# GpSimd's indirect transfers are paced to one tile behind TensorE, in place of three or four

### Which function is being tuned?

```python
logits = (x @ gate_w + gate_b) / TEMP
topk_vals, topk_idx = jax.lax.top_k(logits, TOP_K)      # TOP_K = 2 of E = 8
keep = jax.nn.one_hot(topk_idx, E, dtype=jnp.bool_).any(-2)
gate_probs = jax.nn.softmax(jnp.where(keep, logits, -jnp.inf), axis=-1)
h = jax.nn.gelu(jnp.einsum('bsd,edf->bsef', x, w1) + b1, approximate=False)
expert_out = jnp.einsum('bsef,efd->bsed', h, w2) + b2
out = jnp.einsum('bse,bsed->bsd', gate_probs, expert_out)
...
x = x + 0.5 * gelu_mixture(_layernorm(x))
x = x + state_space(_layernorm(x))
x = x + 0.5 * gelu_mixture(_layernorm(x))
x = x + 0.5 * swiglu_mixture(_layernorm(x))
x = x + rwkv(_layernorm(x))
x = x + 0.5 * swiglu_mixture(_layernorm(x))
```

### What does the change do?

In GpSimd's program of `mixture` the constant that is taken from the given tile of each stream becomes 1. It was 3 in a call whose first kind is gelu, and 4 in the one of swiglu alone. The calls of `keep_pace` inside `send` and `fetch` get their start from it, through `at_tile`; a count of zero or below is no wait.

```diff
             RATE = 2.5 if gelu else 3
-            BEHIND = 3 if gelu else 4
+            BEHIND = 1
             at_tile = lambda n, rate=RATE: (n - BEHIND, rate)
             send(1, after=at_tile(0))
```

### What did one profiled run look like?

The page is one execution under the profiler, slowest core; times in us unless marked ns, Lnnn a source line. Parts: engine busy times, 40 slices in busy tenths (PEclk is TensorE's granted clock), DMA queues, the critical chain, the costliest instruction groups (busy, mean ns, idle before and its releaser), DMA issues. The chain is left out here.

```text
span 1545.8 us, 27420 instructions
## 1 busy us (share of the span) xinstructions
PE 1086.2 (70%) x6835; PEld 910.1 (59%) x6836; DVE 880.7 (57%) x3115; ACT 593.8 (38%) x1746; POOL 744.1 (48%) x721
## 2 busy tenths in 40 slices
PE   3388898456548788787567865299798754768772
PEld 3388898333448788787566855134344344768662
DVE  5453557377844367464545633669969774445442
ACT  1154565466014464543223432252343311324341
POOL 3665357520265553564565443355555536562533
PEclk9898999688569999998778987599999956879895
DMA  8433344100012221322123322000000002222242
GB/s 255 156 99 101 87 129 119 49 1 0 6 62 83 72 85 52 86 78 67 55 81 87 95 78 64 24 0 1 1 0 0 0 14 70 88 77 85 78 118 60
DMA packets 146194, 102.94 MB, mean 67 GB/s; under 512 B 16324, under 2 KB 134934, under 8 KB 146070
## 3 DMA queue, kind: packets, MB, share of 16 engines
q1 hardware_dynamic: 70530, 39.35, 8.8%
q0 software_dynamic: 16384, 33.59, 7.0%
q10 hardware_dynamic: 59156, 28.57, 6.4%
HBM read 52.44 MB, written 49.02 MB: 66 GB/s over the span
## 5 line engine op out<-in xcount | busy, mean ns | idle before, releaser
L595 PE MATMUL gelu_hb<-gelu_xsT,gelu_weights 128*128 128x128 f32 x2208 | 324.8, 293 | 14.3 <-issue 14.2
L595 PEld LDWEIGHTS gelu_hb<-gelu_xsT,gelu_weights 128*128 128x128 f32 x2208 | 298.4, 209 | 16.0 <-issue 15.4
L695 ACT ACTIVATE gelu_hid<-gelu_hb,gelu_weights 128x128 f32<-128x128 f32 x736 | 208.9, 380 | 197.8 <-PE gelu_hb L595 97.9
L1247 POOL DMA_INDIRECT slots_x<-gelu_xn,gelu_index x192 | 191.7, 998 | 141.5 <-PE gelu_hb L595 50.6
L606 PE MATMUL gelu_ob<-w,gelu_hid 128*128 x1472 | 213.4, 288 | 28.0 <-issue 20.0
L606 PEld LDWEIGHTS gelu_ob<-w,gelu_hid 128*128 128x128 f32 x1472 | 193.2, 202 | 33.5 <-issue 33.3
L1258 POOL DMA_INDIRECT raw_s<-slots_y,gelu_index x128 | 124.1, 969 | 129.7 <-PE gelu_hb L595 48.7
L980 DVE TENSOR_TENSOR gelu_ys<-gelu_ob,bias 128x128 f32<-128x128 f32 x184 | 47.5, 287 | 182.1 <-PE gelu_ob L606 83.3
L595 PE MATMUL swiglu_hb<-swiglu_xsT,swiglu_weights 128*128 128x128 f32 x736 | 111.3, 298 | 14.1 <-issue 14.1
L595 PEld LDWEIGHTS swiglu_hb<-swiglu_xsT,swiglu_weights 128*128 128x128 f32 x736 | 102.6, 214 | 15.2 <-issue 15.2
L581 PE MATMUL gelu_turn<-ident,gelu_xs 128*128 128x128 f32 x276 | 60.1, 302 | 70.1 <-ACT gelu_xsT L688 54.3
(11 more groups left out here) (368 smaller groups left out, 2086.9 us busy)
## 6 DMA issues: line engine op xcount, KB each, us to landing
gelu_xs<-slots_x SPq DMA_DIRECT2D x69, 256.0 KB
slots_y<-gelu_ys ACTq DMA_DIRECT2D x138, 128.0 KB
swiglu_xs<-slots_x SPq DMA_DIRECT2D x23, 256.0 KB
slots_y<-swiglu_ys ACTq DMA_DIRECT2D x46, 128.0 KB
slots_x<-gelu_xn,gelu_index POOLq DMA_INDIRECT x192
raw_s<-in_L_ffn_w ACTq DMA_DIRECT2D x12, 256.0 KB
slots_x<-zeros SPq DMA_DIRECT2D x2, 1472.0 KB, 11.8
w<-in_L_ffn_w SPq DMA_DIRECT2D x1, 2048.0 KB, 13.4
```

What stands on the lines that cost most here:

```text
L595: last = pe.matmul(hb[j][:, c * P:(c + 1) * P], weights[:, odd * BODY + j, c * P:(c + 1) * P], xsT[j // SET][:, j % SET, :], start=True, s ...
L695: last = act.activation(hid[:, j % RING, c * P:(c + 1) * P], hb[j][:, c * P:(c + 1) * P], ACT.Gelu, bias=weights[:, odd * BODY + j, FF + c ...
L1247: pool.indirect_dma_start(slots_x[:, :], bass.IndirectOffsetOnAxis(index[p][:, k, g:g + 1], 0), tokens[p][:, g, :], None).then_inc(sent[p] ...
```

### How long did it take before?

| | |
|---|---|
| median of 3 runs | 1549.94 us (1546.18 to 1553.34) |
| profiled execution, own time | 1547.75 us |
| its span | 1545.8 us |
| TensorE matmuls, busy | 1086.2 us (70%) |
| VectorE, busy | 880.7 us (57%) |
| GpSimd, busy | 744.1 us (48%) |
| ScalarE, busy | 593.8 us (38%) |
| indirect sends, 192 (first two calls) and 64 (last call) | 998 and 980 ns each |
| mean granted TensorE clock | 0.854 |

### What was predicted before the run?

The prediction took TensorE, fed by the weight copies and the activations, to set the order, not GpSimd. Its terms summed as 1549.9 + 1 - 2, about 1549 us, with a range of 1540 to 1558 us.

### Did it help?

New time over old: 0.9738, so faster.

The kernel after takes 1508.11 us (median of 4 runs, 1506.42 to 1509.62) against 1549.7 us before. The ratio is 0.9738, with a 95% interval of 0.9706 to 0.9770: 41.6 us faster. The prediction was 1549 us.

The account below looks back on a forecast made before the run.

Parts of the forecast that it names:

- GpSimd is not what bounds the kernel where the change acts: Whole kernel: GpSimd issues paced transfers well ahead of use; TensorE, fed by weight copies and activations, sets the order.
- the sum: Whole kernel: 1549.9 + 1 - 2, about 1549 us.
- Such waits cost it 50.6 us, none of it on the path: Before the gelu sends: GpSimd's waits cost it 50.6 us off the path, and the change makes it idle longer.
- fewer unpaced sends at the mixtures' starts, worth perhaps 1 or 2 us in all: Mixtures' starts: fewer unpaced sends beside first input loads and code fetches, a gain of perhaps 1 or 2 us.
- The first send of part 5 goes later, and a wait for VectorE takes it up: Second call, 727.89 us: send starts some 3 to 7 us later, absorbed by GpSimd's 14.89 us wait for VectorE's variance.
- A load in the last mixture comes up to 2 us late: Last mixture's last sends: load issued at 1333.7 us lands near 1336 us; slower landing costs TensorE up to 2 us.
- The 2.3 us that the prediction used for the landing: Last mixture: a load was waited for 2.3 us on the queue, so the load lands near 1336 us.
- The strongest way to a slower kernel: Each mixture: sends pile up, one or two loads 2 to 4 us late, about 1560 us; slower by over 0.5%: 0.17.
- The other way: Starts of the three mixtures gain 4 us each, giving 1538 us; chance of faster by over 0.5%: 0.20.
- the three forecasts: Whole kernel: 1549 us as predicted, about 1560 us if loads come late, 1538 us if the mixtures' starts gain.

### Why was the prediction wrong?

The main cause of the measured outcome, 41.6 us or 2.6% less, is that the later gates cut GpSimd's unbroken series of indirect transfers. In the kernel before, TensorE was busy for 0.89 of the time beside the first two transfers of a series, for 0.53 beside the fifth and sixth and for 0.24 beside the ninth and tenth, and after a long series it comes back a little behind its end. The change took the number of transfers that stand fifth or later in their series from 198 to 154, and the gain comes to 0.9 us for each of these 44. Cutting series further with a pause of 1.7 us ahead of every four transfers that have a gate, with the old distance to the tile left as it was, brought 68 such transfers and 6.7% less time. Nearly the same pauses in sum, put in pairs ahead of every eight, brought 246 and 3.2% more time.

Step by step:

- "GpSimd is not what bounds the kernel where the change acts" failed, and with it the sum. It was right of the loads: before the change TensorE waited only 0.6 us for loads of expert inputs. But GpSimd held TensorE up by issuing early. In the kernel before, twelve scatters in a row in the last call ran from 1338.65 to 1353.65 us and TensorE did nothing from 1349.1 to 1356.6 us.
- "Such waits cost it 50.6 us, none of it on the path" missed the sign. A wait for TensorE can end a series, so a wait of GpSimd can be worth time. That total hardly moved (47.1 us after); what moved is where the waits stand.
- The term "fewer unpaced sends at the mixtures' starts, worth perhaps 1 or 2 us in all" named the right kind of place and had no size for it. Counted from the start of each call, the transposes of tile 8 came 3.4, 4.1 and 4.7 us earlier. With the later gates for this first paced stream of each call alone the kernel took 6.4 us less, and the whole effect, over all streams, is 41.6 us.
- "The first send of part 5 goes later, and a wait for VectorE takes it up" was right: that wait went from 14.89 to 9.11 us.
- "A load in the last mixture comes up to 2 us late" did not happen: TensorE waited 0.4 us for loads in the whole kernel. The 2.3 us that the prediction used for the landing is one wait of SyncE's queue in the whole span, and not a time from issue to landing.
- The strongest way to a slower kernel, late loads in each mixture, exists, but further out: with a pause ahead of every four transfers TensorE waited 15.6 us for loads, and the kernel still took 102 us less than before.
- The other way, that the starts gain 4 us each and the kernel takes 1538 us, was the nearest of the three forecasts and still too small, since it was tied to the starts and knew nothing of series.

The kernel before had the evidence. TensorE's longest standstills inside the expert tiles (14.9, 14.3, 10.4, 9.7 and 9.3 us) all lie beside series of 8 to 16 transfers, and three of them (14.9, 14.3 and 9.3 us) name ScalarE's copy of the turned tokens as releaser. That copy waits for nothing but TensorE, and the transposes that it takes had ended 18.0, 17.1 and 10.9 us before it began, and TensorE's last matmul of any kind 14.4, 13.8 and 8.8 us before. Where compute engines that feed one another all stand and the DMA engines are busy for 15 to 20%, the engine that still works is the one to ask about.

What TensorE lacks in a long series is the answer of the engines behind it, and these go on late because TensorE's own counts reach them late. In the longest standstill of the kernel before, all of TensorE's matmuls had ended by 946.28 us and ScalarE was free from 955.42 us, but its copy, which waits for counts of TensorE alone, began at 960.68 us, 2.9 us after the last of 16 transfers had been issued. What holds the counts up is open. Scatters of a quarter of the bytes left the time as it was (ratio 1.0000), so it is not the bytes of the scatters. With the pauses ahead of every four GpSimd was busy for 187 us more, and that kernel was the fastest, so it is not GpSimd's being busy. Whether it is the writing of descriptors, their number or the completion signals of the transfers was not tried.

The Trainium skill, in "SBUF — State Buffer", section "SBUF: two separate sides", states that among the engines' ports only the pair shared by VectorE and GpSimd contends, and that TensorE and ScalarE never wait on anyone there. No run here shows which port is at work; what the runs show is that TensorE does stand beside GpSimd's issuing, 0.24 busy at the ninth and tenth transfer against 0.89 at the first two, so this rule about ports can't be read as a promise that the engines don't disturb one another.

### What carries over to other kernels?

Look at how many indirect transfers GpSimd issues back to back, and put TensorE's busy time beside them by place in the series; if it falls from the fifth on, as here, try to break the series with waits or other GpSimd work, four at a time. A gate that looks like idle time on an engine off the path can be what the path lives on. Test the length of the series and the lateness apart: one pause ahead of four and two ahead of eight add nearly the same delay, and here gave 0.933 and 1.032 of the time. And where a wait's releaser has long been done, compare the end of the releasing work with the start of the waiting one: the difference is what was lost on the way.

### What was not expected of the hardware?

- An indirect transfer takes GpSimd 0.95 us, and in a series they start 1.26 us apart. Beside the first four TensorE is busy for 0.87 to 0.93 of the time, beside the fifth and sixth for 0.53 to 0.58, beside the seventh and eighth for 0.27 to 0.38.
- A break of about 2 us between fours was enough here: in the kernel that has it nearly everywhere, TensorE is at 0.87 to 0.90 beside the transfers of a four.
- TensorE's counts can reach ScalarE late beside a long series: a copy began at 960.68 us whose transposes had ended at 942.71 us, with ScalarE free for the last 5.25 us.
- A standstill costs more than itself, since the granted clock falls to its lower level, 1.2 GHz. TensorE had stood from 1349.1 us beside the series of twelve, and the clock was 0.50 in the stretch from 1353.6 to 1358.6 us, in which it began again; over the kernel it is 0.854 before, 0.867 after, 0.888 with pauses ahead of fours and 0.842 with two ahead of eights.
